# Input normalisation moved from a setup stage of its own into layer 0's projection, and most of the modulation vectors to the last layer's border

## The chip, the cores and the metric

One Trainium2 chip; the program runs on all 8 of its NeuronCores. The time is the device time in microseconds (us) of the slowest core. Each core has five engines that run side by side and wait for each other by semaphores: TensorE (PE; its weight loads are shown as PEld), VectorE (DVE), ScalarE (ACT), GpSimd (POOL) and SyncE (SP), which here issues the DMAs.

## The reference, cut to what matters

The input x is 4096 tokens of 256 values. Two blocks follow each other; only what the change touches is shown.

```python
mod = (_silu(L0_c) @ L0_wmod).reshape(1, 6, 1, -1)
sa, ca, ga, sb, cb, gb = (mod[:, i] for i in range(6))
ga = (2 * (ga >= 0) - 1) * jnp.maximum(jnp.abs(ga), 0.25)      # gb likewise
h = _layernorm(x) * (1 + ca) + sa
x = x + ga * _L0_attn_ref(h, ...)          # 4 layers of linear attention + MLP
h = _layernorm(x) * (1 + cb) + sb
x = x + gb * _L0_ffn_ref(h, ...)           # 8 experts
...                                        # block 2: the same with L1_c, L1_wmod
```

In a layer of `_L0_attn_ref`, K = elu(x Wk + bk) + 1 and Q likewise, KV and Ksum are sums over all tokens, and the attention output is Q KV / (Q Ksum + 1e-6), followed by Wo, two gelus, a layer norm, an MLP (W1, W2) and another layer norm.

So sa and ca of block 1 are needed before the first projection. ga, sb, cb, gb of block 1 and all six vectors of block 2 are needed only after the fourth layer.

## The kernel before, in words

Every core computes the four attention layers for all 4096 tokens and then its own window. `setup` (L234 to L374) runs first and is a block of its own, closed by a barrier over all engines; then comes `layers`.

**setup.** SyncE loads the vectors `prm`, x in 8 tiles of 512 tokens (`xt`, L256, L259, L264), the two modulation matrices `wmod` of 1536 KB each (L257, L260), and the first 1536 columns (Wq, Wk, Wv) of layer 0's weights (`stage_a`, L266). ScalarE makes sc = silu(c) (L288). TensorE forms the modulation vectors with matmuls that have one column as moving operand (L306: 12 chunks of output with 2 matmuls each for either block; block 1's stand ahead of the tiles of x, and block 2's stand in six parts between them). For each tile of x, VectorE measures mean and variance (`bn_stats` L348, `bn_aggr` L352, L355), GpSimd raises the variance to the power -1/2 (`rstd`, L231), VectorE normalises (`xn`, L363), TensorE transposes 8 blocks of 128 x 128 (L143) into PSUM, and ScalarE scales by 1 + ca, adds sa and writes `xcur` (L293). Behind tile 5 ScalarE rounds the staged weights to fp32r (`whi`, L299), and GpSimd makes the remainder (`wlo`, L283).

**Products.** Each fp32 product is made of three fp32r ones: high x high, high x low and low x high (`products`, L122, L123 and L127). VectorE rounds a tile of x (`high`, L1008) into `x_h`, and GpSimd makes `x_l` (L588).

**A layer** has a projection, a border (`prologue`) and a row of turns (one tile of tokens each). The order of the work is written out by hand on each engine. The tiles, called units in the projection, have 256, 384, 384 and six times 512 tokens. For unit u TensorE makes k(u), v(u), q(u), 12 matmuls each. ScalarE makes for keys and queries a relu of the negative and an exp (`negatives` L679, `exponentials` L685), and the positive relu (L692, L700). It also rounds an eighth of the layer's remaining weights per unit (`rest_of_weights`, L715). VectorE sums keys and values (`key_sum` L1030, `value_sum` L1040), closes the query (`minus_one` L1048, `plus_one` L1055) and rounds the tile that is two units ahead (L1008). GpSimd makes the low part of that tile (L588) and of the eighth of the weights (L578). Units 6 to 8 have their keys, values and queries at the end of the projection. PSUM has eight banks; in units 0 to 5, k, v and q turn through three pairs of them, and banks 6 and 7 are free.

**The border of the last layer** (`prologue(3)`): the totals over all tokens are known, VectorE divides, TensorE makes the product with Wo (L881 to L886), two gelus and a sum follow, transposes (L136), statistics, the normalised rows, transposes back (L143), ScalarE writes x_h, and the first turn's products start (L926). Between these TensorE fills its time with transposes of the identity that nobody reads (`keep_busy`, L150): 30, 9, 20 and 9 of them.

```python
pe.wait_ge(*read_of(L, "v", 6))
keep_busy(pe, ps, 0, ident, 30)
...
product_a(L, 0)
keep_busy(pe, ps, 0, ident, 9)
tokens_a(L, 0)
keep_busy(pe, ps, 0, ident, 20)
channels_a(L, 0)
keep_busy(pe, ps, 0, ident, 9)
```

After the last layer's totals (`tot_s`) SyncE loads what the experts stage needs (L564 to L568).

Of the kernel before, what the change touches and what calls it, by code (L numbers as in the profile page):

```python
# [233 lines left out]
def setup(nc, m, io):  # L234

    with ExitStack() as ctx:
        sem = semaphores(nc, ctx)
        sb = lambda n, s, dt=F32: ctx.enter_context(nc.sbuf_tensor(n, s, dt))
        R_X, R_N = 4, 2
        PARTS_1 = 6  # L240
        xt = sb("xt", [P, R_X, NB, D])
        xn = sb("xn", [P, R_N, NB, D])
        stats, mv = (m.stats_a, m.stats_b), (m.mv_a, m.mv_b)
        veps, rstd = (m.veps_a, m.veps_b), (m.rstd_a, m.rstd_b)
        sc = sb("sc", [P, 2 * KC])
        sgn, mag = sb("sgn", [P, 4, KC]), sb("mag", [P, 4, KC])
        wm = m.wide[:].rearrange("p c n -> p (c n)")[:, 0:2 * KC * 6 * D].rearrange("p (l k n) -> p l k n", l=2, k=KC)
        prm_in, wmod_in, x_in = sem("prm_in"), [sem("wmod_in0"), sem("wmod_in1")], [sem("x_in%d" % r) for r in range(R_X)]
        s = named(sem, "su_", "ident_z whi_s silu_s mod_mm mod_cp mod_a mod_b mod_s st ag var rs nm back evac")
        block = ctx.enter_context(nc.Block())  # L250

        @block.sync
        def _(sp):
            x_rows = io["x"].rearrange("(t b p) d -> t p b d", b=NB, p=P)
            sp.dma_start(m.prm[:], io["prm"]).then_inc(prm_in, 16)
            sp.dma_start(xt[:, 0], x_rows[0]).then_inc(x_in[0], 16)  # L256
            sp.dma_start(wm[:, 0], io["wmod"][0]).then_inc(wmod_in[0], 16)  # L257
            for t in range(1, R_X):
                sp.dma_start(xt[:, t], x_rows[t]).then_inc(x_in[t], 16)  # L259
            sp.dma_start(wm[:, 1], io["wmod"][1]).then_inc(wmod_in[1], 16)  # L260
            for t in range(R_X, NT):

                sp.wait_ge(s["nm"], t - R_X + 1)
                sp.dma_start(xt[:, t % R_X], x_rows[t]).then_inc(x_in[t % R_X], 16)  # L264
                if t == R_X:
                    sp.dma_start(m.stage_a[:], io["wl0"][0, :, 0:W_O]).then_inc(m.stage_a_in, 16)  # L266
# [35 lines left out]
        def _(pe):  # L302
# [11 lines left out]
            for t in range(NT):  # L314
# [4 lines left out]
                if 1 <= t <= PARTS_1:  # L319

                    if t == 1:
                        pe.wait_ge(wmod_in[1], 16)
# [2272 lines left out]
```

## Time and profile before

| what | us |
|---|---|
| median of 3 runs | 1464.7 (1464.63 to 1466.09) |
| the profiled execution | 1466.53 |
| its span on the slowest core (core 3) | 1465.0 |
| spans of the 8 cores | 1453.5 to 1465.0 |
| TensorE / VectorE / ScalarE / GpSimd busy, core 3 | 1361.2 / 931.0 / 923.0 / 712.1 |

All times of rows are of core 3 and count from the start of its span. Matmuls are pipelined, so the busy times of neighbours overlap; what one costs is the distance from start to start. The page's 40 slices (36.6 us each) show TensorE at these tenths, the first slice at the left:

```profile
PE   5899999999998999999999999999988899998897
PEclk9699999999999999999999999999998999999799
```

Only the first slice, with setup, is clearly emptier than the rest, and the second, which holds the rest of setup, has the lowest clock.

### The profile page before, as it was taken

How to read it: one execution, taken by the hardware profiler on the slowest of the kernel's cores; microseconds unless marked ns; L12 is line 12 of the kernel's file. 1: busy time of each engine (PE TensorE's matmuls, PEld its weight loads, DVE VectorE, ACT ScalarE, POOL GpSimd, SP SyncE). 2: the span in 40 equal slices, each digit the busy share in tenths (PEclk: the TensorE clock that was granted, in tenths of full speed). 3: DMA queues.
4: the chain of work that ended last, by engine and by line, in shares of the span. 5: the costliest groups of instructions: out<-in, count | busy, mean ns of one | idle time of the engine just before them, and what ended most of it. 6: DMA issues, size and time to landing. Idle time of an engine off the chain costs nothing. (4 is left out here: it accounts for less than half of the span.)

```text
span 1465.0 us, 23839 instructions; the slowest of 8 cores (1453.5 to 1465.0 us)
## 1 busy us (share of the span) xinstructions
PE 1361.2 (93%) x7302; PEld 1173.2 (80%) x7302; DVE 931.0 (64%) x1789; ACT 923.0 (63%) x1530; POOL 712.1 (49%) x555
## 2 busy tenths in 40 slices
PE   5899999999998999999999999999988899998897
PEld 5887888887878988888878888878776887777796
DVE  5568777863677778834686878635743666757431
ACT  1696676665986686576876766657645776647221
POOL 2443565556444655546535565565535584314411
PEclk9699999999999999999999999999998999999799
DMA  7110000000110000000100000000120534230000
GB/s 224 52 54 19 1 1 1 1 1 1 51 37 1 1 1 1 1 0 9 62 19 1 1 1 1 1 1 22 52 98 1 151 116 98 76 115 5 1 1 15
DMA packets 16082, 47.59 MB, mean 32 GB/s; under 512 B 1220, under 2 KB 7244, under 8 KB 13144
## 3 DMA queue, kind: packets, MB, share of 16 engines
q1 hardware_dynamic: 15960, 46.07, 10.3%
q8 instruction: 63, 1.03, 0.3%
q14 instruction: 59, 0.48, 0.1%
HBM read 45.52 MB, written 0.55 MB: 31 GB/s over the span
## 5 line engine op out<-in xcount | busy, mean ns | idle before, releaser
L633 POOL TENSOR_TENSOR h_l<-hf,h_h 128x512 fp32r<-128x512 f32 (+3 forms) x232 | 273.5, 1193 | 150.4 <-ACT h_h L790 150.4
L787 ACT ACTIVATE hf<-ps,prm 128x512 f32<-128x512 f32 (+3 forms) x232 | 148.3, 639 | 223.0 <-PE ps L932 120.7
L926 PE MATMUL ps<-x_h,whi 128*128 128x512 f32 (+3 forms) x464 | 178.3, 387 | 12.1 <-ACT h_h L790 8.1
L960 PE MATMUL ps<-h_h,whi 128*128 128x512 f32 (+3 forms) x464 | 170.9, 371 | 0.0
L961 PE MATMUL ps<-h_h,wlo 128*128 128x512 f32 (+3 forms) x464 | 169.9, 369 | 0.0
L927 PE MATMUL ps<-x_h,wlo 128*128 128x512 f32 (+3 forms) x464 | 169.8, 369 | 0.0
L1128 DVE RECIPROCAL V<-V 128x512 f32<-128x512 f32 (+3 forms) x50 | 150.4, 3013 | 7.0 <-POOL V L606 2.6
L790 ACT ACTIVATE h_h<-ps,prm 128x512 fp32r<-128x512 f32 (+3 forms) x232 | 147.2, 634 | 0.0
L964 PE MATMUL ps<-h_l,whi 128*128 128x512 f32 (+3 forms) x464 | 133.8, 369 | 4.5 <-POOL h_l L633 4.5
L932 PE MATMUL ps<-x_l,whi 128*128 128x512 f32 (+3 forms) x464 | 128.9, 369 | 0.9 <-DVE x_l L1161 0.8
L122 PE MATMUL ps<-x_h,whi 128*128 128x512 f32 (+4 forms) x316 | 116.1, 370 | 5.2 <-DVE x_h L1008 3.0
L123 PE MATMUL ps<-x_h,wlo 128*128 128x512 f32 (+4 forms) x316 | 114.9, 366 | 0.0
L231 POOL TENSOR_TENSOR rstd_b<-veps_b,minus_half 128x4 f32<-128x4 f32 (+2 forms) x38 | 53.4, 1405 | 122.2 <-DVE veps_b L219 89.4
L926 PEld LDWEIGHTS ps<-x_h,whi 128*128 128x128 f32 x464 | 88.2, 190 | 29.2 <-issue 18.3
L612 POOL TENSOR_TENSOR v_l<-V,v_h 128x512 fp32r<-128x512 f32 (+3 forms) x50 | 64.2, 1288 | 77.1 <-ACT v_h L739 77.1
L964 PEld LDWEIGHTS ps<-h_l,whi 128*128 128x128 f32 x464 | 84.9, 189 | 18.8 <-issue 5.3
L960 PEld LDWEIGHTS ps<-h_h,whi 128*128 128x128 f32 x464 | 87.5, 188 | 13.5
L961 PEld LDWEIGHTS ps<-h_h,wlo 128*128 128x128 f32 x464 | 87.6, 189 | 13.1
L927 PEld LDWEIGHTS ps<-x_h,wlo 128*128 128x128 f32 x464 | 88.3, 190 | 10.7
L932 PEld LDWEIGHTS ps<-x_l,whi 128*128 128x128 f32 x464 | 84.1, 188 | 15.6 <-issue 2.3
L127 PE MATMUL ps<-x_l,whi 128*128 128x512 f32 (+4 forms) x316 | 90.3, 367 | 1.4 <-POOL x_l L588 1.4
L588 POOL TENSOR_TENSOR x_l<-xcur,x_h 128x1024 fp32r<-128x1024 f32 (+4 forms) x28 | 60.9, 2182 | 54.6 <-DVE x_h L1008 54.6
(360 smaller groups left out, 3411.3 us busy)
## 6 DMA issues: line engine op xcount, KB each, us to landing
xcur<-in_wmoe SPq DMA_DIRECT2D x9, 1024.0 KB, 6.2
stage_b<-in_wl SPq DMA_DIRECT2D x16, 320.0 KB, 2.9
wide<-in_wmoe SPq DMA_DIRECT2D x5, 1024.0 KB, 5.5
xt<-in_x SPq DMA_DIRECT2D x8, 512.0 KB, 8.8
stage_b<-in_wl SPq DMA_DIRECT2D x16, 256.0 KB, 2.7
xcur<-in_wf SPq DMA_DIRECT2D x4, 1024.0 KB, 8.1
wide<-in_wmod SPq DMA_DIRECT2D x2, 1536.0 KB, 14.0
stage_a<-in_wl SPq DMA_DIRECT2D x4, 768.0 KB, 6.1
```

The lines of the kernel that those rows point to most:

```text
L122: pe.matmul(out, wh, mh, start=start and i == 0, stop=False)
L123: pe.matmul(out, wl, mh, start=False, stop=False)
L633: pool.tensor_tensor(h_l[:, n % R_HH, 0:w], hf[:, n % R_HF, 0:w], h_h[:, n % R_HH, 0:w].bitcast(F32), ALU.subtract).then_inc(s["h_l_s"], 1)
L787: act.activation(hf[:, n % R_HF, 0:w], ps[:, n % R_BANK, 0:w], ACT.Gelu_apprx_tanh, bias=vec(L, "b1", n))
L790: act.activation(h_h[:, n % R_HH, 0:w], ps[:, n % R_BANK, 0:w], ACT.Gelu_apprx_tanh, bias=vec(L, "b1", n)).then_inc(s["h_s"], 1)
L926: pe.matmul(ps[:, n % R_BANK, 0:w], wh, x_h[:, r, k, 0:w], start=k == 0, stop=False)
L927: pe.matmul(ps[:, n % R_BANK, 0:w], wl, x_h[:, r, k, 0:w], start=False, stop=False)
L932: mm = pe.matmul(ps[:, n % R_BANK, 0:w], wpair(W_1, k, FF, n)[0], x_l[:, r, k, 0:w], start=False, stop=k == KC - 1)
L960: pe.matmul(ps[:, 2 + c, 0:w], wh, h_h[:, n % R_HH, 0:w], start=n == 0, stop=False)
L961: pe.matmul(ps[:, 2 + c, 0:w], wl, h_h[:, n % R_HH, 0:w], start=False, stop=False)
L964: mm = pe.matmul(ps[:, 2 + c, 0:w], weight(whi, W_2, n, D, c), h_l[:, n % R_HH, 0:w], start=False, stop=n == FC - 1)
L1128: dve.reciprocal(out, out).then_inc(s["rec_s"], 1)
```

## The change

`setup` goes, with its barrier. Its work is spread over `layers`, with x now cut into the nine tiles of the projection:

- **Loads.** Ahead of layer 0 only the 4 chunks of `wmod` with sa and ca of block 1 are loaded (512 KB), and Wk, Wv, Wq in three pieces. x is staged in `x1` and `V`, three tiles in turn, and its normalised rows in `ga` and `f2`.
- **bring_in**, on each engine, normalises tiles 0 to 2, transposes tiles 0 and 1, and splits Wk, Wv, Wq.
- **Layer 0's projection.** In unit u the tiles of NORMED_IN[u] are measured and normalised on VectorE (`measure_in`, `norm_in`) and those of BROUGHT_IN[u] transposed by TensorE (`channels_in`), written by ScalarE (`evac_in`) and rounded by VectorE. The rounding of layer 0's remaining weights stays with ScalarE.
- **The other 20 chunks** of modulation (40 one-column matmuls) take the place of the last border's keep_busy calls, in steps of 6, 3, 5 and 4 chunks, and 2 more stand behind the first products of the first turn. Their 2560 KB of weights go into free columns of `wide`, loaded once layer 2 no longer reads them. VectorE copies and closes them (`some_columns`, `other_columns`).
- SyncE's loads for the experts wait for the last of these matmuls as well.

```diff
-def setup(nc, m, io):
...
+        rows_of = lambda buf: buf.rearrange("p c n -> p (c n)").rearrange("p (b d) -> p b d", d=D)
+        xt, xn = (rows_of(x1[:, 0]), rows_of(x1[:, 1]), rows_of(V[:])), (yn_a, yn_b)
+        R_X, R_N = len(xt), len(xn)
+        in_stats, in_mv, in_veps, in_rstd = (m.stats_a, m.stats_b), (m.mv_a, m.mv_b), (m.veps_a, m.veps_b), (m.rstd_a, m.rstd_b)
+        BROUGHT_IN = {0: (2,), 1: (3,), 2: (4,), 3: (5, 6), 4: (7,), 5: (8,)}
+        NORMED_IN = {0: (3,), 1: (4,), 2: (5, 6), 3: (7,), 4: (8,)}
+        HEAD_COLUMNS = 2 * KC
+        wm_head = Q[:, :, 3072:3072 + HEAD_COLUMNS * P]
+        wm_rest, wm_last = Q[:, :, 3072:3072 + 4 * KC * P], Q[:, :, 1536:1536 + 6 * KC * P]
+        COLUMNS = [(0, j) for j in range(HEAD_COLUMNS, 6 * KC)] + [(1, j) for j in range(6 * KC)]
+        MOD_STEPS = (6, 3, 5, 4, 2)
+        MOD_BANKS = (1, 3)
...
+            sp.dma_start(m.prm[:], io["prm"]).then_inc(prm_in, 16)
+            rows(0)
+            sp.dma_start(wm_head, io["wmod"][0][:, :, 0:HEAD_COLUMNS * P]).then_inc(wm_in, 16)
+            first_weights(W_K)
+            rows(1)
+            first_weights(W_V)
+            first_weights(W_Q)
+            rows(2)
+            part(0, 0)
+            rows(3)
+            part(0, 1)
+            rows(4)
+            part(0, 2)
+            part(0, 3)
+            rows(5)
+            rows(6)
+            part(0, 4)
+            rows(7)
+            part(0, 5)
+            rows(8)
+            part(0, 6)
+            part(0, 7)
+            next_weights(0)
...
+                    if L == LAYERS - 1 and t == SLOTS - 1:
+                        sp.wait_ge(s["v_s"], KC * g_of(L, 0))
+                        sp.dma_start(wm_rest, io["wmod"][0][:, :, HEAD_COLUMNS * P:]).then_inc(wm_late, 16)
+                        sp.dma_start(wm_last, io["wmod"][1]).then_inc(wm_late, 16)
...
             sp.wait_ge(s["tot_s"], LAYERS)
+            sp.wait_ge(s["mod_mm"], 1 + len(MOD_STEPS))
...
+            def bring_in():
+                norm_in(0)
+                first_low(1, W_K)
+                norm_in(1)
+                first_low(2, W_V)
+                low(0, 0)
+                first_low(3, W_Q)
+                pool.wait_ge(s["w_low"], 3)
+                pool.memset(warm[:], 0.0).then_inc(s["stage_a_free"], 1)
+                norm_in(2)
+                low(0, 1)
+            def project(L, u):
+                if L:
+                    low(L, u)
                 if L and u == 2:
                     norm_b(L - 1, END)
                 if 0 < u < ahead(L)[1]:
                     split_rest(L, u - 1)
+                if L == 0:
+                    for v in BROUGHT_IN.get(u, ()):
+                        low(L, v)
+                    for v in NORMED_IN.get(u, ()):
+                        norm_in(v)
...
+            def bring_in():
+                act.wait_ge(prm_in, 16)
+                act.activation(sc[:], m.prm[:, COL_C:COL_C + 2 * KC], ACT.Silu).then_inc(s["silu_s"], 1)
+                first_high(W_K)
+                act.wait_ge(s["mod_s"], 1)
+                evac_in(0)
+                first_high(W_V)
+                first_high(W_Q)
+                evac_in(1)
+                act.wait_ge(s["nprm_s"], 1)
+                act.wait_ge(s["warm_s"], 1)
...
+                if L == 0:
+                    for v in BROUGHT_IN.get(u, ())[:1]:
+                        evac_in(v)
                 if u in beside(L):
                     queries(L, u)
+                if L == 0:
+                    for v in BROUGHT_IN.get(u, ())[1:]:
+                        evac_in(v)
...
+            def mod_step(i):
+                if i == 0:
+                    pe.wait_ge(wm_late, 32)
+                at = sum(MOD_STEPS[:i])
+                modulation(COLUMNS[at:at + MOD_STEPS[i]], MOD_BANKS[i > 0])
+            def channels_in(t):
+                pe.wait_ge(s["in_nm"], t + 1)
+                if t >= 2:
+                    pe.wait_ge(s["in_evac"], t)
+                to_channels(pe, ps, in_bank(t), xn[t % R_N], TILES[t][1], ident).then_inc(s["in_back"], 1)
+            def bring_in():
+                pe.wait_ge(m.constants, 1)
+                keep_busy(pe, ps, 6, ident, 40)
+                pe.wait_ge(s["silu_s"], 1)
+                pe.wait_ge(wm_in, 16)
+                modulation([(0, j) for j in range(HEAD_COLUMNS)], 3)
+                channels_in(0)
+                channels_in(1)
...
             def project(L, u):
                 if u == 0:
-                    wait(pe, s["stage_a_free"], L)
+                    if L:
+                        pe.wait_ge(s["stage_a_free"], L + 1)
+                    else:
+                        pe.wait_ge(s["w_low"], 1)
                 product_of(L, "k", u)
                 if L and u == 2:
                     channels_b(L - 1, END)
+                early = BROUGHT_IN.get(u, ())[:1] if L == 0 and u else ()
+                if (L, u) == (0, 0):
+                    pe.wait_ge(s["w_low"], 2)
                 if u not in ahead(L):
                     product_of(L, "v", u)
+                for v in early:
+                    channels_in(v)
+                if (L, u) == (0, 0):
+                    pe.wait_ge(s["w_low"], 3)
                 if u in beside(L):
                     product_of(L, "q", u)
+                if L == 0:
+                    for v in BROUGHT_IN.get(u, ())[len(early):]:
+                        channels_in(v)
...
                     product_of(L, "q", early)
                 else:
                     pe.wait_ge(*read_of(L, "v", 6))
-                    keep_busy(pe, ps, 0, ident, 30)
+                    mod_step(0)
                 pe.wait_ge(s["low_s"], PARTS * (L + 1))
                 if late(L):
                     product_a(L, 0)
@@ -909,11 +945,18 @@
                     product_of(L, "q", last, range(1, KC))
                 else:
                     product_a(L, 0)
+                    pe.wait_ge(*read_of(L, "v", 7))
+                    mod_step(1)
+                    tokens_a(L, 0)
+                if late(L):
+                    keep_busy(pe, ps, 0, ident, 20)
+                else:
+                    mod_step(2)
+                channels_a(L, 0)
+                if late(L):
                     keep_busy(pe, ps, 0, ident, 9)
-                    tokens_a(L, 0)
-                keep_busy(pe, ps, 0, ident, 20)
-                channels_a(L, 0)
-                keep_busy(pe, ps, 0, ident, 9)
+                else:
+                    mod_step(3)
...
+                    if n == 0 and ffn == 0 and L == LAYERS - 1:
+                        pe.wait_ge(s["mod_cp"], 3)
...
+                        if L == LAYERS - 1 and j == 0:
+                            pe.wait_ge(s["mod_cp"], 1)
                         first_products()
+                        if L == LAYERS - 1 and j == 0:
+                            mod_step(4)
...
+            def bring_in():
+                measure_in(0)
+                norm_in(0)
+                measure_in(1)
+                head_columns()
+                norm_in(1)
+                high(0, 0)
+                measure_in(2)
+                high(0, 1)
+                norm_in(2)
...
             def project(L, u):
+                if L == 0:
+                    key_sum(L, u)
+                    value_sum(L, u)
+                    for v in BROUGHT_IN[u]:
+                        high(L, v)
+                    for v in NORMED_IN.get(u, ()):
+                        measure_in(v)
+                    query(L, u)
+                    for v in NORMED_IN.get(u, ()):
+                        norm_in(v)
+                    return
...
+                if L == LAYERS - 1:
+                    some_columns()
...
+                if L == LAYERS - 1:
+                    other_columns()
```

## Rows read from the trace of the kernel before

**Rows 1.** The windows view: busy time per engine, granted clock, DMA share, GB/s.

```profile
core 3: us, PE busy (x) PEld busy (x) DVE busy (x) ACT busy (x) POOL busy (x), PEclk, DMA share, GB/s
14.00:24.00 10.00, 10.00 (x48) 10.00 (x49) 6.55 (x26) 0.00 (x0) 2.37 (x2) 1.00 0.94 298
34.00:36.00 2.00, 2.00 (x12) 2.00 (x10) 1.89 (x10) 1.15 (x2) 1.17 (x1) 0.50 0.75 237
66.27:72.82 6.55, 6.55 (x37) 6.27 (x37) 4.33 (x12) 6.10 (x11) 3.14 (x2) 1.00 0.13 41
81.26:89.60 8.34, 8.34 (x37) 6.71 (x36) 5.16 (x11) 7.37 (x11) 3.00 (x2) 1.00 0.38 126
```

**Rows 2.** The timeline, first 16 us: what ended each first wait on data.

```profile
3.67 1.28 ACT L288 ACT_TABLE_LOAD   x1 [3.67 <-DMA prm<-in_prm]
...
8.67 1.41 DVE L348 BATCH_NORM_STATS2 stats_a<-xt 128x6 f32<-128x256 f32 x4 [8.67 <-DMA xt<-in_x]
...
13.81 10.37 PE L306 MATMUL ps<-sc,wide 128*128 128x1 f32 x48 [13.81 <-DMA wide<-in_wmod]
15.21 1.41 DVE L348 BATCH_NORM_STATS2 stats_b<-xt 128x6 f32<-128x256 f32 x4 [4.37 <-DMA xt<-in_x]
```

**Rows 3.** The timeline of TensorE at the end of setup, at k(0)'s second half, k(1) and k(6).

```profile
29.34 1.07 PE L143 MATMUL ps<-ident,xn 128*128 128x128 f32 x8 [0.58 <-ACT xcur L293]
30.24 0.95 PE L306 MATMUL ps<-sc,wide 128*128 128x1 f32 x8
...
34.54 1.71 PE L306 MATMUL ps<-sc,wide 128*128 128x1 f32 x8
...
53.31 0.77 PE L127 MATMUL ps<-x_l,whi 128*128 128x256 f32 x2 [0.70 <-POOL x_l L588]
...
59.66 0.34 PE L122 MATMUL ps<-x_h,whi 128*128 128x384 f32 x1
...
97.99 0.39 PE L122 MATMUL ps<-h_h,whi 128*128 128x512 f32 x1
```

**Rows 4.** The groups by line, first 56 us, shapes kept apart.

```profile
L293 ACT ACTIVATE xcur<-ps,modc 128x512 f32<-128x512 f32 x16 | 11.6, 774 | 31.9 <-PE ps L143 31.9
...
L363 DVE TENSOR_SCALAR xn<-xt,mv_a,rstd_a 128x256 f32<-128x256 f32 x16 | 5.5, 409 | 0.0
...
L231 POOL TENSOR_TENSOR rstd_b<-veps_b,minus_half 128x4 f32<-128x4 f32 x4 | 4.9, 1220 | 15.6 <-DVE veps_b L355 15.6
```

**Rows 5.** The timeline of GpSimd, then of VectorE, in layer 0's projection.

```profile
100.44 2.85 POOL L588 TENSOR_TENSOR x_l<-xcur,x_h 128x1024 fp32r<-128x1024 f32 x1
...
115.92 1.29 POOL L578 TENSOR_TENSOR wlo<-stage_b,whi 128x512 fp32r<-128x512 f32 x1 [1.77 <-ACT whi L715]
...
84.62 1.23 DVE L1055 SCALAR_TENSOR_TENSOR wide<-neg,wide 128x1024 f32<-128x1024 f32 x1 [0.47 <-ACT wide L700]
...
101.36 3.01 DVE L1055 SCALAR_TENSOR_TENSOR wide<-neg,wide 128x1024 f32<-128x1024 f32 x1 [0.33 <-ACT wide L700]
...
113.67 3.36 DVE L1128 RECIPROCAL V<-V 128x256 f32<-128x256 f32 x2 [0.88 <-POOL V L606]
```

**Rows 6.** The timeline of TensorE at the last border.

```profile
1057.84 0.39 PE L881 MATMUL ps<-v_h,whi 128*128 128x320 f32 x1 [2.43 <-ACT v_h L739]
...
1059.17 1.35 PE L886 MATMUL ps<-v_l,whi 128*128 128x320 f32 x4
...
1068.45 0.89 PE L143 MATMUL ps<-ident,ga 128*128 128x128 f32 x6 [2.38 <-DVE ga L224]
1069.28 2.18 PE L150 MATMUL ps<-ident 128*128 128x128 f32 x9
...
1072.59 0.33 PE L927 MATMUL ps<-x_h,wlo 128*128 128x320 f32 x1
```

**Rows 7.** The timeline of SyncE, then of ScalarE, around the end of layer 3.

```profile
1057.32 0.45 SPq L568 DMA_DIRECT2D wide<-in_wl  x1
...
1124.02 2.00 ACT L1420 ACTIVATE we_h<-wide 128x1024 fp32r<-128x1024 f32 x2
```

More of the change, by code:

```diff
@@ L436, in g_of, with in_bank @@
             return NL * L + t
+        def in_bank(t):
+            return 6 if t else 0
         def slot(u):
@@ L551, in _, with rows @@
         def _(sp):
-            for L in range(LAYERS):
-                for t in range(PARTS):
-                    src, at, n = part_of_rest(L, t)
-                    wait(sp, s["low_s"], PARTS * L + t + 1 - SLOTS)
-                    sp.dma_start(src, io["wl0"][L, :, at:at + n]).then_inc(stage_b_in[t % SLOTS], 16)
+            def rows(t):
+                a, w = TILES[t]
+                wait(sp, s["in_nm"], t - R_X + 1)
+                sp.dma_start(xt[t % R_X][:, 0:w // P], io["x"][a:a + w].rearrange("(b p) d -> p b d", p=P)).then_inc(x_in[t % R_X], 16)
@@ new lines, in measure_in @@
+            def measure_in(t):
+                u, nb = t % 2, TILES[t][1] // P
+                dve.wait_ge(x_in[t % R_X], 16 * (t // R_X + 1))
+                wait(dve, s["in_nm"], t - 1)
+                for b in range(nb):
+                    e = dve.bn_stats(in_stats[u][:, b], xt[t % R_X][:, b])
+                e.then_inc(s["in_st"], 1)
+                dve.wait_ge(s["in_st"], t + 1)
+                for b in range(nb):
+                    e = dve.bn_aggr(in_mv[u][:, b], in_stats[u][:, b])
+                e.then_inc(s["in_ag"], 1)
+                dve.wait_ge(s["in_ag"], t + 1)
+                dve.tensor_scalar(in_veps[u][:, 0:nb], in_mv[u][:, 0:nb, 1], 1e-5, None, ALU.add).then_inc(s["in_var"], 1)
@@ new lines, in norm_in @@
+            def norm_in(t):
+                u, nb = t % 2, TILES[t][1] // P
+                wait(dve, s["in_back"], t - R_N + 1)
+                dve.wait_ge(s["in_rs"], t + 1)
+                for b in range(nb):
+                    e = dve.tensor_scalar(xn[t % R_N][:, b], xt[t % R_X][:, b], in_mv[u][:, b, 0:1], in_rstd[u][:, b:b + 1], ALU.subtract, ALU.mult)
+                e.then_inc(s["in_nm"], 1)
+            def bring_in():
[8 more added lines that the diff above has]
+                norm_in(2)
@@ L2522, in build_program @@
         m = shared(nc, ctx)
-        setup(nc, m, io)
         layers(nc, m, io)
```

218 lines of the change are left out of this document (86 added, 132 removed).

## The prediction

> **What bounds it now.** I read the table of engines first: TensorE is busy 93% of the span, so only a stretch in which it is slow or idle can give much. The 40 slices show one at the front. The windows view then prices layer 0's projection, where the work is to go: a unit of 512 tokens takes 8.3 us with TensorE busy throughout, ScalarE 7.4 and VectorE 5.2; a unit of 384 takes 6.6, with 6.1 and 4.3 [rows 1]. TensorE sets the pace there, ScalarE follows closely, and VectorE has 2 to 3 us to spare. The timeline shows that k(0)'s low terms, which mark the true start of the projection, stand at 53.31, k(1) starts at 59.66 and k(6) at 97.99 [rows 3]. Setup itself waits first on data: `prm` at 3.67, x at 8.67, wmod at 13.81 and the second x at 15.21 [rows 2].
>
> **The start.** By issue order 83, 595, 2131 and 2643 KB had been asked for up to the four landings of [rows 2], so from 8.67 on some 300 KB land per us, and the first 595 KB are slower. The new order has cumulated 339 KB at x(0), 851 at the head of wmod, 1107 at Wk, 1491 at x(1), 1747 at Wv, 2003 at Wq, 2387 at x(2). By interpolation that is 6.2, 9.5, 10.4, 11.7, 12.5, 13.4 and 14.5 us. On VectorE, x(1) gates the rest: measuring 3 blocks costs 3 x 0.35 (four in 1.41 [rows 2]) plus aggregation, 1.8 in all, to 13.5; head_columns stands behind it, to 14.0. GpSimd's rstd (1.2 for four values [rows 4], taken as 1.0) ends at 14.5, norm_in(1) (3 x 0.35) at 15.6. TensorE transposes 6 blocks; 8 cost 1.07 at the high clock [rows 3], twice that at the low one, so k(0) starts at about 17.2. ScalarE writes tile 0 until 14.9 and rounds Wv until 15.6 (0.7, as any write of 512 [rows 4]). GpSimd makes Wv's low part until 17.0 (1.3 for 512 [rows 5]) and then tile 0's (half of the 2.4 to 2.9 of a 1024 [rows 5]), until 18.3. The low terms start at 18.4 against 53.31: **-34.9 us**. From there unit 0 goes as before. I bound this by -37 (x(1) lands with less behind it) and -32 (each landing as late as the one after it). nprm, the silu, Wk's split and the 40 new transposes of the identity lie beside these waits, and the loads of layer 0's remaining weights have their data before ScalarE asks: nothing.
>
> **What the projection takes on.** TensorE: tiles 2 to 8 are 54 blocks at 1.07/8 = 0.134 [rows 3], +7.2. ScalarE: per 512 tokens two writes, 1.4 from start to start (2 x 0.774 busy [rows 4]), 7.4 + 1.4 = 8.8 against TensorE's 8.3 + 1.1 = 9.4. VectorE: 4 bn_stats in 1.41 [rows 2], 4 norms as long (0.409 busy each [rows 4], overlapping), and some 0.6 for aggregation, 3.5 per tile, so 5.2 + 3.5 = 8.7. The sums fit under TensorE, but the order doesn't. I walked the queues with these durations. In unit u TensorE does k, v, transposes, q. The transposes need norm_in of the unit before; this stands behind query() on VectorE and rstd on GpSimd (behind the 2.4 to 2.9 us of the tile's low part). query() needs ScalarE's exp of q, q stands behind the transposes, and ScalarE's write of the tile stands ahead of the queries. So each unit's transposes hang on the last unit's.
> - Unit 0: ScalarE's evac_in(2) stands ahead of its queries, but TensorE transposes tile 2 behind q(0). Queries come 2 us late, norm_in(3) ends 2.1 us after v(1).
> - Unit 1: norm_in(4) ends 0.9 us after v(2).
> - Unit 2 (384 wide, 4.3 us of VectorE's own) normalises two tiles, 4.3 + 7.0 = 11.3 against TensorE's 6.6 + 1.1. Its neighbours' slack absorbs some; TensorE waits 1.3 us ahead of tile 5.
> - Unit 3: high(6) waits for evac_in(6), behind queries(3) on ScalarE, and measure_in(7) stands behind it. TensorE waits 3.4 us ahead of tile 7.
> - Unit 4: about even. Unit 5 normalises none.
>
> These waits are 7.7 us. Some ten handovers lie newly on this chain; I charge 1.4 for them, 0.14 each, an estimate that no row prices by itself; the bounds below take it in. Projection: 7.2 + 7.7 + 1.4 = **+16.3**, k(6) at about 79.4 instead of 97.99. Bounds: +9 (the waits vanish in reordering I misjudge) and +24 (each chain 2 us longer). From k(6) on nothing changes.
>
> **The last border.** The 36 matmuls of steps 0 to 3 are no longer than the 68 transposes: 8 one-column matmuls take 0.95 at the high clock and 1.71 at the low one [rows 3]. The 4 of step 4 (0.5 to 0.9) stand where TensorE waits for the first hidden chunk. VectorE's small operations fall into its idle time. Their loads go out when layer 2's values are done, with nothing else in the queue. What is not free is the clock. The granted clock was 0.50, which is 1.2 GHz, when eight took 1.71 [rows 1, 3]. Before that, 48 of them in a row took 10.37 us [rows 2], 0.216 each, the low clock's price throughout, though TensorE never paused. So such matmuls did not lift the clock. At the border it is now high for Wo's first eight products (1057.84 to 1059.17, 0.17 each) and for the transposes (channels_a: 6 blocks in 0.89, tokens_a alike); it is low from 1069.28 (9 in 2.18) to 1072.59 [rows 6]. With the fill gone I expect the low clock over all of it: Wo's twelve products +0.8, two times 6 blocks +0.6 and +0.5, the first turn's products +1.1, **+3.0**. Bounds: 0 and +6 (the first turn takes as long to speed up as unit 0 did, 53.31 to nearly 59.66).
>
> The experts' loads go out some 20 us later, at about 1075 of the old count instead of up to 1057.32; each lands within about 17 us, and the first reader is at 1124.02 [rows 7]. The cover is some 30 us: nothing. If it were gone, each us late would count whole.
>
> **Sum.** -34.9 + 16.3 + 3.0 = -15.6. The profiled execution took 1466.53 us, with a span of 1465.0, and becomes 1450.9. The median of the runs shown is 1.8 below it, 1464.7, so I forecast **1449.1**.
>
> **Rivals.**
> 1. *The one-column matmuls keep the clock as the transposes did.* The border then costs 0: 1449.1 - 3.0 = 1446.1. Against: the 48 in a row above. For: it is one stretch only, and the granted clock reads 1.00 in it [rows 1], which these durations contradict. The Trainium skill, "TensorE: Matmul & The Clock Gate", section "What's actually happening", says that the default state is throttled and activity releases it, which taken plainly includes these matmuls. Chance 0.14.
> 2. *TensorE stays the bound of the projection.* The waits cost 1 instead of 9.1: 1449.1 - 8.1 = 1441. For: the sums by engine. Against: the order above. 0.12.
> 3. *VectorE is held by GpSimd.* plus_one took 3.01 us beside GpSimd's 1024-wide subtraction, 1.23 elsewhere, ending 1.1 us after it [rows 5]. measure_in now comes exactly when GpSimd starts the tile's low part. Were bn_stats and norm held so, six tiles would lose 2.0 each: 1449.1 + 12 = 1461. Against: a reciprocal, one input from SBUF, ran 2 x 1.68 with GpSimd's L578 beside it, as long as without [rows 5], and norm takes 0.41 for 256 beside rstd [rows 4]. The skill's "SBUF — State Buffer", "Who interferes with whom", says that a VectorE instruction with at most one SBUF input outside the 2-port modes does not contend, but that tensor_scalar can enter such a mode; by the first half this rival is worth 0, by the second norm could be held. 0.15.
> 4. *Slower: the low clock stays through layer 0's projection.* The waits in each unit let it fall again and again. Products of units 1 to 5 cost 2 x 6.6 + 3 x 8.3 = 38 more, the transposes 7.2, while 9.1 of waits are covered: 1449.1 + 38 + 7.2 - 9.1 = 1485. It ends above 1464.7 once some 31 of those 60 us run at 1.2 GHz, since each costs half. For: unit 0, 256 wide, took 6.35 us (53.31 to 59.66 [rows 3]), nearly as long as one of 384, so it ran at the low clock. Against: the full units ran at 1.00 [rows 1], and the low clock after the border's wait of 2.4 us ended again at 1072.59 [rows 6]. 0.07.
>
> **How the numbers follow.** My forecast has 0.52, alone 1443 to 1456. The range takes in rivals 2 in part and 3: 1440 to 1459 leaves out the slow case and the outer part of 2 and 3. A measurement of this kernel tells about 0.2% (2.9 us) from no change. Faster by more: 0.52 + 0.14 + 0.12 and most of rival 3, less my doubt about the walk, 0.88; within 0.2%: 0.05; slower: 0.07.
>
> **What would show it.** The low terms of k(0) at 17 to 20 us; k(6) at 77 to 82; TensorE idle before L143 with norm as releaser, longest in unit 4; bn_stats at 0.35 from start to start beside GpSimd's L588; one-column matmuls at 0.21 and Wo's products at 0.27 at the last border. The experts' first read must come as long after layer 3 as before. k(6) before 74 or after 86, or a projection with a clock under 0.8, would make the forecast wrong.

## The result: slower by 13 us, and the profile after

The changed kernel took **1478.58 us** (1478.23 to 1479.82), the one before beside it 1465.2: ratio 1.0092, interval 1.0075 to 1.011. The forecast of 1449.1 missed in size and in sign. (Executions in which one half of the chip ran longer at a lower clock than the other are left out of every comparison; of the kernel of experiment 3 only one is left, so its trace is read on the cores of the undisturbed half.)

The clock is what a reader should see first. Below is the windows view of the changed kernel's slowest core.

```profile
core 1: us, PE busy (x) PEld busy (x) DVE busy (x) ACT busy (x) POOL busy (x), PEclk, DMA share, GB/s
32.00:34.00 2.00, 1.87 (x9) 1.90 (x10) 1.82 (x7) 0.00 (x0) 0.00 (x0) 0.50 0.44 86
...
60.00:80.00 20.00, 13.83 (x57) 11.47 (x58) 13.04 (x33) 10.17 (x15) 7.98 (x4) 0.76 0.19 58
...
100.00:120.00 20.00, 20.00 (x78) 16.65 (x77) 12.55 (x31) 14.48 (x22) 4.71 (x6) 0.81 0.15 47
...
160.00:200.00 40.00, 39.92 (x214) 38.91 (x213) 30.71 (x55) 22.96 (x43) 21.57 (x21) 0.81 0.00 1
...
240.00:300.00 60.00, 60.00 (x291) 49.65 (x291) 47.08 (x77) 38.34 (x61) 34.07 (x26) 0.97 0.00 1
```

Two things are new. Between 30 and 82 us the clock falls four times to 0.50 (1.2 GHz). And from about 86 to 245 us it stands at 0.81, a level between the two that [rows 1] show, with TensorE busy for most of it. I call this **the stretch**. It came on all eight cores of this execution (on cores 6 and 7 it ends at 200 us), and behind k(6), at 95 us, it lies in code that the diff does not touch.

The same program timed again, on two chips, took 1468.86 us (ratio 1.0037, 1.0013 to 1.0061) and 1468.67 us (1.0027, 1.0016 to 1.0037); most of these executions had no stretch. So the change itself costs 3 to 4 us, and the stretch made it 13. Without the stretch the time still lies outside the forecast range of 1440 to 1459. The execution without it, `f1_after_again`, is the one to set beside the kernel before:

```profile
core 1: us, PE busy (x) PEld busy (x) DVE busy (x) ACT busy (x) POOL busy (x), PEclk, DMA share, GB/s
60.00:80.00 20.00, 13.32 (x59) 11.20 (x60) 13.84 (x36) 10.15 (x15) 7.97 (x4) 0.86 0.20 65
...
100.00:120.00 20.00, 18.96 (x85) 15.05 (x84) 15.05 (x32) 16.11 (x26) 6.14 (x8) 1.00 0.17 50
...
160.00:200.00 40.00, 37.64 (x219) 35.41 (x218) 31.27 (x52) 26.70 (x50) 21.96 (x21) 1.00 0.00 1
```

ScalarE's table loads are good landmarks, since each stands at one place of the program. The table gives starts on the slowest core of each execution (3, 1 and 1):

| landmark | before | without the stretch | with it (first timing) |
|---|---|---|---|
| k(0), low terms | 53.31 | 18.39 | 17.74 |
| k(6) | 97.99 | 95.11 | 95.28 |
| table load after the projection | 115.79 | 112.90 | 114.85 |
| table load ahead of the last border | 1047.04 | 1044.93 | 1057.92 |
| table load after layer 3's turns | 1121.57 | 1125.82 | 1137.87 |
| last table load | 1386.73 | 1388.62 | 1398.42 |
| the execution | 1466.53 | 1468.41 | 1478.23 |

The start gained what was forecast, 34.9 us (35.6). By k(6) all but 2.9 (2.7) was spent: the projection took on 32.0 us (32.9) instead of 16.3. The last border and the turns behind it cost 6.4 (5.4) instead of 3.0. Where the stretch came, the distance to the kernel before grew by 13.6 between k(6) and the last border; without it, by 0.8.

**Where the projection lost it.** TensorE's timeline in the execution without the stretch; the brackets give the idle time ahead and what ended it.

```profile
18.39 0.77 PE L127 MATMUL ps<-x_l,whi 128*128 128x256 f32 x2 [0.33 <-POOL x_l L523]
...
32.51 1.26 PE L143 MATMUL ps<-ident,f 128*128 128x128 f32 x8 [3.40 <-DVE f L1096]
...
45.11 1.94 PE L143 MATMUL ps<-ident,ga 128*128 128x128 f32 x8 [3.70 <-DVE ga L1096]
...
60.61 1.94 PE L143 MATMUL ps<-ident,f 128*128 128x128 f32 x8 [4.33 <-DVE f L1096]
...
65.88 1.04 PE L143 MATMUL ps<-ident,ga 128*128 128x128 f32 x8
...
78.58 1.94 PE L143 MATMUL ps<-ident,f 128*128 128x128 f32 x8 [6.07 <-DVE f L1096]
...
91.40 1.07 PE L143 MATMUL ps<-ident,ga 128*128 128x128 f32 x8 [0.65 <-DVE ga L1096]
```

The waits sit where the prediction put them, but they are 3.4, 3.7, 4.3, 6.1 and 0.7 us instead of 2.1, 0.9, 1.3, 3.4 and nothing: 18.2 in all instead of 7.7. After three of the five, eight transposes take 1.94, not the 1.07 of [rows 3], so TensorE's clock had fallen. VectorE's timeline shows why:

```profile
29.73 2.52 DVE L1096 TENSOR_SCALAR f<-x,mv_b,rstd_b 128x256 f32<-128x256 f32 x4
...
37.41 0.69 DVE L1125 CAST x_h<-xcur 128x1024 fp32r<-128x1024 f32 x1 [2.86 <-PE ps L127]
...
42.23 2.59 DVE L1096 TENSOR_SCALAR ga<-x,mv_a,rstd_a 128x256 f32<-128x256 f32 x4
...
50.85 0.69 DVE L1125 CAST x_h<-xcur 128x1024 fp32r<-128x1024 f32 x1 [3.74 <-PE ps L127]
...
60.27 1.37 DVE L1096 TENSOR_SCALAR ga<-x,mv_a,rstd_a 128x256 f32<-128x256 f32 x4
...
70.58 0.69 DVE L1125 CAST h_h<-xcur 128x1024 fp32r<-128x1024 f32 x1 [3.67 <-ACT xcur L627]
```

high(u+2) (L1125) rewrites the slot that q(u) reads, so it waits for the end of q(u). Behind it on VectorE stand the measuring, the query and the normalising for the next transposes; q(u+1) stands behind those transposes on TensorE. So each unit's high() starts only when q(u) ends, and q(u+1) only after the work behind that high(): a closed ring over two engines, whose length sets the pace of the projection. The normalising also takes 2.52 to 2.59 for four blocks and only 1.37 at 60.27.

**The last border**, same execution:

```profile
1044.93 1.28 ACT L756 ACT_TABLE_LOAD   x1
...
1049.92 2.75 PE L822 MATMUL ps<-sc,wide 128*128 128x1 f32 x24
...
1055.74 0.61 PE L917 MATMUL ps<-v_h,whi 128*128 128x320 f32 x1 [3.06 <-ACT v_h L733]
...
1059.07 2.56 PE L822 MATMUL ps<-sc,wide 128*128 128x1 f32 x12
...
1063.11 4.26 PE L822 MATMUL ps<-sc,wide 128*128 128x1 f32 x20
...
1067.88 1.49 PE L143 MATMUL ps<-ident,ga 128*128 128x128 f32 x6 [0.51 <-DVE ga L224]
...
1069.30 3.57 PE L822 MATMUL ps<-sc,wide 128*128 128x1 f32 x16
...
1072.74 0.61 PE L969 MATMUL ps<-x_h,whi 128*128 128x320 f32 x1
...
1076.08 1.70 PE L822 MATMUL ps<-sc,wide 128*128 128x1 f32 x8
```

Step 0 has 6 chunks of 2 matmuls and shows x24, step 3 has 4 chunks and shows x16: a float32 matmul of one column is **two** records. I had read x8 as eight matmuls. Step 3 therefore takes 3.57 us, not 1.7, and ends about where the first product starts (1069.30 + 3.57 = 1072.87 against 1072.74): it is on the path. Wo's products follow each other by 0.27 (1056.14, 1056.40), against 0.17 in [rows 6]. On this core the first turn's products stay at 0.27 until 1081; on core 3 of the same execution they are at 0.15 from 1074 on, and the border and its turns take 78.17 there against 80.89 here. All eight cores lie near one of these two numbers.

### The profile page after: what moved, and what is told of

The parts are those of the page before. It is cut to its first block and busy times, and to the rows that moved or that the text cites. A ratio compares the mean times of both kernels' runs of the same rounds, so it can differ in the third digit from the quotient of the medians.

```text
span 1476.7 us, 23810 instructions; the slowest of 8 cores (1465.2 to 1476.7 us)
## 1 busy us (share of the span) xinstructions
PE 1373.5 (93%) x7274; PEld 1183.0 (80%) x7274; DVE 942.1 (64%) x1787; ACT 926.5 (63%) x1534; POOL 711.3 (48%) x559
## 5 line engine op out<-in xcount | busy, mean ns | idle before, releaser
L969 PE MATMUL ps<-x_h,whi 128*128 128x512 f32 (+3 forms) x464 | 181.3, 393 | 11.3 <-ACT h_h L784 7.0
L970 PE MATMUL ps<-x_h,wlo 128*128 128x512 f32 (+3 forms) x464 | 173.3, 376 | 0.0
L122 PE MATMUL ps<-x_h,whi 128*128 128x512 f32 (+4 forms) x316 | 119.6, 382 | 2.6 <-DVE neg L1147 2.6
L578 POOL TENSOR_TENSOR v_l<-V,v_h 128x512 fp32r<-128x512 f32 (+3 forms) x50 | 64.1, 1286 | 78.2 <-ACT v_h L733 78.2
L1009 PEld LDWEIGHTS ps<-h_l,whi 128*128 128x128 f32 x464 | 86.2, 192 | 18.8 <-issue 5.0
```

Of the source, the lines that this page charges most:

```text
L122: pe.matmul(out, wh, mh, start=start and i == 0, stop=False)
L969: pe.matmul(ps[:, n % R_BANK, 0:w], wh, x_h[:, r, k, 0:w], start=k == 0, stop=False)
L970: pe.matmul(ps[:, n % R_BANK, 0:w], wl, x_h[:, r, k, 0:w], start=False, stop=False)
L1009: mm = pe.matmul(ps[:, 2 + c, 0:w], weight(whi, W_2, n, D, c), h_l[:, n % R_HH, 0:w], start=False, stop=n == FC - 1)
```

## The experiments

Each kernel was timed in three rounds beside the kernel before on the same chip.

**1. The ring taken apart.** VectorE's order in layer 0 becomes key_sum, measure_in, value_sum, norm_in, query, high; GpSimd takes rstd ahead of the tile's low part.

```diff
                     key_sum(L, u)
+                    for v in NORMED_IN.get(u, ()):
+                        measure_in(v)
                     value_sum(L, u)
+                    for v in NORMED_IN.get(u, ()):
+                        norm_in(v)
+                    query(L, u)
                     for v in BROUGHT_IN[u]:
                         high(L, v)
-                    for v in NORMED_IN.get(u, ()):
-                        measure_in(v)
-                    query(L, u)
-                    for v in NORMED_IN.get(u, ()):
-                        norm_in(v)
```

> The changed kernel with one order altered: in layer 0's projection VectorE measures the next tile behind key_sum, normalises it behind value_sum, and does query() and then high() last; GpSimd makes rstd ahead of the tile's low part. No operation is added or taken away. Theory A (TensorE's waits ahead of its transposes come from the order of VectorE's queue: high waits for q(u), and measuring, query and norm stand behind it): the waits of 3.4, 3.5, 4.3, 6.1 and 0.4 us are gone, k(6) starts at 70 to 75 us instead of 95.3. Theory B (VectorE is simply overloaded): k(6) stays above 88. For the granted clock of 0.81 from about 85 to 250 us: theory P (it follows from the pauses of TensorE in the projection) expects 1.00 there and a time of 1436 to 1452; theory S (it follows from the earlier start, the early transposes of the identity or anything else of the change) expects 0.81 again and 1455 to 1466.

Measured: **1450.5 us** in three executions and 1458.7 in a fourth with the stretch; ratio 0.991, 0.9869 to 0.995. TensorE no longer waits ahead of the transposes, and they run fast; the last row is k(6), the DVE row the normalising:

```profile
28.79 1.39 DVE L1096 TENSOR_SCALAR f<-x,mv_b,rstd_b 128x256 f32<-128x256 f32 x4 [0.40 <-POOL rstd_b L231]
...
30.71 1.03 PE L143 MATMUL ps<-ident,f 128*128 128x128 f32 x8
...
38.80 1.03 PE L143 MATMUL ps<-ident,ga 128*128 128x128 f32 x8
...
75.61 0.47 PE L122 MATMUL ps<-h_h,whi 128*128 128x512 f32 x1
```

k(6) stands at 75.61, 19.5 us earlier with the same work; over the eight cores it is 74.1 to 75.6 against 92.4 to 95.6. So the order of the two queues made all that the projection lost beyond the forecast. Two things went with it at once, though: the ring, and the slow normalising, which takes 1.38 to 1.39 here. Experiment 7 takes away the second alone.

**2. The border filled again.** The changed kernel with filling matmuls (18, 4, 10, 1) behind the pieces of modulation.

> The changed kernel with transposes of the identity added behind the modulation steps of the last border (18, 4, 10 and 1 of them). Theory C (one-column matmuls do not hold TensorE's clock, and the border lost 5.7 us by the low clock, 1068.7 to 1093.1 against 1057.8 to 1076.6): the clock is high again in most of the border, the stretch from Wo's first product to the first W2 product falls from 24.4 to 19 to 21 us, and the time by 3 to 6 us against the changed kernel. Rival (the added matmuls and VectorE's small operations take the time): the stretch stays at 24 or grows. The 0.81 stretch after layer 0's projection stays as it is, since nothing ahead of the last border is touched.

Measured: 1478.05, ratio 1.0097 (1.0081 to 1.0113), border and turns 79.6 us (1056.98 to 1136.56) against 79.95. From Wo's first product to the first W2 product it took 23.7 us on six cores and 21.1 and 22.0 on two, against 22.6 to 25.3 in the changed kernel, so theory C's 19 to 21 did not come. The windows of its slowest core show why:

```profile
core 6: us, PE busy (x) PEld busy (x) DVE busy (x) ACT busy (x) POOL busy (x), PEclk, DMA share, GB/s
1068.00:1076.00 8.00, 7.07 (x56) 6.86 (x55) 5.38 (x11) 2.20 (x4) 1.25 (x3) 0.92 0.01 2
1076.00:1093.00 17.00, 17.00 (x76) 16.51 (x77) 8.65 (x13) 6.28 (x13) 5.56 (x6) 0.54 0.14 37
```

The 18 filling matmuls ahead of Wo's products lift the clock there; behind the later pieces, which stay in place, it falls back.

**3. Thin matmuls in the border before.** The kernel before with one-column matmuls in place of its filling there.

```diff
-                    keep_busy(pe, ps, 0, ident, 30)
+                    fill(L, 30, 12)
```

> The kernel before, with the last border's transposes of the identity replaced by as many one-column matmuls as the change has there (12, 6, 10 and 8), nobody reads them. Nothing of layer 0 is touched. Theory C: the border alone costs 3 to 6 us, 1468 to 1471, with the low clock through it. Rival (the border's loss in the changed kernel comes from the modulation's own work on VectorE, its copies and the step behind the first products): within 1 us of the kernel before. Layer 0 keeps a clock of 1.00 from 60 us on.

The one execution left took 1468.98 us, against 1465.5 for the kernel before. Border and turns took 77.7 to 79.4 us on the four cores read (before: 74.2 to 75.2), with the same rows ahead of the first product as above:

```profile
1062.08 4.24 PE L902 MATMUL ps<-ident 128*128 128x1 f32 x20
...
1066.83 1.49 PE L143 MATMUL ps<-ident,ga 128*128 128x128 f32 x6 [0.50 <-DVE ga L224]
...
1068.24 3.57 PE L902 MATMUL ps<-ident 128*128 128x1 f32 x16
```

So one-column matmuls alone, without loads or modulation, cost 3 to 5 us: at 0.21 a record they keep TensorE busy and leave the clock low.

**4. Pauses in the kernel before**: TensorE waits for the value sums ahead of q(1) to q(4).

> The kernel before, in which TensorE waits in units 1 to 4 of layer 0's projection for value_sum of the same unit before it starts q(u): four pauses of 2 to 4 us, with setup as it was. Theory P (pauses bring on the 0.81 clock): a granted clock of 0.81 for some 150 us behind the projection, costing 10 to 15 us beside the 12 to 18 us of the pauses themselves, 1487 to 1498. Theory S: the clock returns to 1.00 after each pause, and the time is 1475 to 1483.

Measured: 1483.73 without the stretch and 1496.5 to 1497.7 in three executions with it. It looked like proof that pauses cause the stretch. The second time, on another chip (`g4_old_pauses_again`):

> The kernel before with pauses ahead of q in units 1 to 4, again, now beside the changed kernel. Theory P: undisturbed 1482 to 1485 us, and more runs with a stretch at 0.81 (1493 to 1498 us) than the kernel before has. Theory L: as few as the kernel before, since a pause only thins the load.

Measured: 1486.62, 1484.2 to 1488.4, **no stretch in four executions**. Pauses of 3.2 to 4.1 us in four units, which cost some 20 us in all, do not bring it by themselves.

**5. Without the filling at the start.**

```diff
-                keep_busy(pe, ps, 6, ident, 40)
```

> The changed kernel without the 40 filling matmuls at its start (the first head modulation then starts at a low granted clock). Theory P (the 0.81 stretch of the clock behind the projection comes from the projection's stop-and-go): the start gets up to 1 us longer or stays, k(0) low terms at 17.7 to 18.7, the pauses ahead of the transposes stay (3.4, 3.5, 4.3, 6.1 us), the granted clock is 0.81 from about 85 to 250 us on most cores, and the time is 1477 to 1480 us. Theory S (it comes from the dense start): no stretch at 0.81, windows from 100 to 240 us at 1.00, and 1463 to 1468 us.

Measured: 1468.79 (1.0028, 1.0017 to 1.0039) and no stretch in nine. That matched theory S, and I nearly took it. The control was missing: the changed kernel had not run on that chip. So both ran side by side:

> The changed kernel itself once more, as the control for the two kernels beside it on the same chip. Theory S (the start's filling together with the stop-and-go brings the stretch at 0.81, whatever the chip): 1477 to 1480 us, granted clock 0.81 from about 90 to 240 us. Rival (it is the chip: another one has no stretch with the same program): 1464 to 1468 us, with the clock at 1.00 from 90 us on.

> The changed kernel without the 40 filling matmuls at its start, again, now beside the changed kernel itself. Theory S: 1466 to 1470 us with no stretch at 0.81, 9 to 12 us below the changed kernel on this chip. Rival (the chip decides): within 2 us of the changed kernel.

Measured: 1468.86 with the filling, 1469.25 (1.0037, 1.0015 to 1.0059) without it, the stretch in 2 of 9 and in 4 of 10 executions. Theory S fell. The filling earns nothing that these runs can measure (without the stretch the kernel lacking it is 0.8 us faster on this chip), and it is not the cause.

**6. The pauses filled** with transposes of the identity (24, 26, 34, 48, 4).

> The changed kernel with TensorE's waits ahead of the transposes of units 1 to 4 filled by matmuls on the identity (24+26, 34, 48 and 4 of them), the waits themselves as before. Theory P: the transposes take 1.03 us instead of 1.94 for eight, q's matmuls 0.23 instead of 0.43, so k(6) comes 4 to 7 us earlier than 95.28 (88 to 91), the granted clock behind the projection stays 1.00, and the time is 1460 to 1468 us. Theory S (the stretch at 0.81 comes from the start or from the load as a whole, a continuous load making it likelier): k(6) earlier by as much, the stretch stays, 1472 to 1475 us. A third, that filling costs as much as it brings because VectorE is late anyway: k(6) at 93 to 96.

> The changed kernel with the pauses ahead of the transposes filled, again, now beside the changed kernel. Theory L (a denser TensorE in the first 85 us makes the stretch at 0.81 likelier): more runs with the stretch than the changed kernel has beside it; undisturbed 1460 to 1462 us. Theory P (the pauses make it likelier): fewer runs with it; undisturbed the same 1460 to 1462 us.

Measured: 1460.8 (1460.7 to 1461.6) and 1459.8 (1459.2 to 1460.9) without the stretch, the latter 8.7 us under the changed kernel beside it; with all executions the ratios are 1.0018 (0.9986 to 1.0051) and 0.9975 (0.9951 to 0.9999). In the first of the two timings k(6) is at 86.2 to 88.1 over the cores, some 7 us earlier: the waits stay, but the work behind them runs at the high clock. So the low clock is worth some 7 of the 32 us. The stretch came in 4 of 7 and in 2 of 5; the other altered kernels on the same chips, the control included, had it in 0 of 9, 0 of 10 and 1 of 9, and in 1 of 8, 4 of 10 and 0 of 4. Core 5 with it, then core 7 of the same execution:

```profile
core 5: us, PE busy (x) PEld busy (x) DVE busy (x) ACT busy (x) POOL busy (x), PEclk, DMA share, GB/s
60.00:80.00 20.00, 19.24 (x117) 16.65 (x116) 15.25 (x40) 12.99 (x20) 11.02 (x6) 0.98 0.30 78
80.00:90.00 10.00, 9.80 (x45) 8.13 (x44) 6.83 (x14) 7.59 (x12) 4.99 (x4) 0.81 0.12 34
```

```profile
core 7: us, PE busy (x) PEld busy (x) DVE busy (x) ACT busy (x) POOL busy (x), PEclk, DMA share, GB/s
60.00:80.00 20.00, 19.26 (x118) 16.61 (x117) 15.02 (x38) 13.12 (x20) 11.28 (x6) 1.00 0.31 68
80.00:90.00 10.00, 9.19 (x47) 7.45 (x46) 7.30 (x15) 8.06 (x13) 5.18 (x4) 1.00 0.14 34
```

On core 5 it follows 20 us in which TensorE hardly paused, so theory P is out as a whole explanation; core 7 was as busy and did not have it.

**7. The normalising unlocked.** GpSimd's split of weights waits until VectorE has normalised.

```diff
+                    if L == 0 and u - 1 in NORMED_IN:
+                        pool.wait_ge(s["in_nm"], NORMED_IN[u - 1][-1] + 1)
```

> The changed kernel in which GpSimd's split of the rest of a unit in layer 0's projection waits for the normalising of the unit ahead. Theory of the lock (VectorE's normalising is stretched by GpSimd's operation beside it): norm takes 1.37 to 1.40 for four instead of 2.52 to 2.59 in units 1 to 4, each pause ahead of the transposes is 1.0 to 1.3 us shorter, and k(6) comes 3 to 5 us earlier (90 to 92); the time is 1473 to 1476 us if the stretch at 0.81 stays. Rival (the lock is only where the time is shown; GpSimd's work then arrives late for q's or k's low terms): k(6) at 95 or later, 1478 us or more.

Measured: 1461.05 (0.9978, 0.9968 to 0.9987), k(6) at 88.32, 6.8 us earlier. The row of GpSimd lies beside the normalising in the changed kernel and behind it here; first the changed kernel, then this one:

```profile
29.35 2.52 DVE L1096 TENSOR_SCALAR f<-x,mv_b,rstd_b 128x256 f32<-128x256 f32 x4
...
29.22 1.54 POOL L513 TENSOR_TENSOR wlo<-stage_b,whi 128x640 fp32r<-128x640 f32 x1
```

```profile
29.74 1.38 DVE L1098 TENSOR_SCALAR f<-x,mv_b,rstd_b 128x256 f32<-128x256 f32 x4
...
31.33 1.56 POOL L513 TENSOR_TENSOR wlo<-stage_b,whi 128x640 fp32r<-128x640 f32 x1 [1.69 <-DVE f L1098]
...
31.38 1.06 PE L143 MATMUL ps<-ident,f 128*128 128x128 f32 x8 [2.48 <-DVE f L1098]
```

The lock is real, 1.1 to 1.2 us in each of four units. A shorter pause also lets some transposes keep the clock (1.06 here), so the gain is more than the lock. With the ring left in place k(6) is at 85.3 to 88.3 over the cores, against 74.1 to 75.6 in experiment 1: the larger part of that gain is the ring's.

> The changed kernel in which GpSimd's split waits for the normalising, again, now beside the changed kernel itself. Theory (the unlocked normalising takes 7 to 9 us out of the projection, and its shorter pauses also keep the stretch at 0.81 away): 1459 to 1463 us, no stretch. Rival (the chip decided on the stretch): 7 to 9 us below the changed kernel whatever the clock does.

Measured beside the changed kernel (1468.86): 1461.0 (1460.5 to 1461.8) in the four executions without the stretch, which came in 5 of 9; with all of them the ratio to the kernel before is 1.0000 (0.9972 to 1.0028). So unlocking does not keep it away either.

**8. The old border's filling, modulation moved into the turns.** Six chunks and 18 filling matmuls ahead of the products, then 9, 20, 9; the other 14 chunks two at a time between tokens of the last turns. Once on top of experiment 1, once alone.

> The kernel of e1_norm_ahead with the last border's old filling matmuls (18, then 9, 20, 9) and only six of its twenty chunks of modulation ahead of the products; the other fourteen go two at a time between the tokens of the last layer's turns. Theory B (the one-column matmuls between the border's steps, at 0.24 to 0.43 us each as two records and at granted clock 0.50, cost 4 to 6 us): from the last border's table load to the turns' 76 to 78 us instead of 80.9, and 1446 to 1449 us. Rival (the same matmuls cost the same wherever they stand, 28 records at 0.11 to 0.21): 79 to 81 us, and 1450 to 1451 us.

> The changed kernel with the border of e8_ahead_border_old_fill alone: six chunks of modulation and 18 filling matmuls ahead of the products, then 9, 20 and 9 as before, the other fourteen chunks between the tokens of the last layer's turns. Theory B (the pieces of modulation between the border's steps cost it): from the last border's table load to the turns' 77.5 to 79 us instead of 80.9, and 2 to 3 us off the changed kernel's undisturbed time: 1465 to 1467 us. Rival (nothing, as the turns pay for the moved pieces in the changed kernel's own order): 80.5 us or more, and the same time.

Measured: on top of experiment 1 **1448.4** without the stretch (1447.1 to 1449.8; ratio 0.9903, 0.9878 to 0.9927), border and turns 78.17 on its slowest core against 80.88 on that of experiment 1. Alone 1467.4 without the stretch (1464.9 to 1469.6) against 1468.4; with all executions 1.0038 (1.0011 to 1.0065). Border and turns alone are 78.2 to 80.6 over the cores against 78.1 to 80.9. The chain of the first:

```profile
1042.31 2.35 PE L150 MATMUL ps<-ident 128*128 128x128 f32 x20
...
1047.04 0.89 PE L143 MATMUL ps<-ident,ga 128*128 128x128 f32 x6 [2.38 <-DVE ga L224]
...
1047.86 1.20 PE L150 MATMUL ps<-ident 128*128 128x128 f32 x9
...
1053.77 0.95 PE L822 MATMUL ps<-sc,wide 128*128 128x1 f32 x8
...
1055.55 0.95 PE L822 MATMUL ps<-sc,wide 128*128 128x1 f32 x8
```

From Wo's first product to the first W2 product these two kernels take 19.5 to 20.7 us over the cores, the changed kernel 22.6 to 25.3 and the kernel before 18.8 to 19.1: with its filling the border is nearly as fast as before. Seven pieces of 0.95 in the turns, where TensorE has no gap, then cost most of it again. The rival had the larger part of the truth: these matmuls cost their own time nearly wherever they stand. The border's low clock costs up to 2.7 us on top, the distance between the two groups of cores above; in the time of the whole kernel the gain is 1 us alone, within the spread of its executions, and 2 us on top of experiment 1, between two chips.

**9. The best of them**: experiments 1 and 8 without the filling at the start.

> The kernel of e8_ahead_border_old_fill without the 40 filling matmuls at its start. Theory S: the first products start 0.5 to 1.0 us later, no core shows the stretch at 0.81 in any run, 1447 to 1450 us. Rival (the filling earns more than that): 1451 us or more.

Measured: **1447.9 us** (1447.4 to 1448.3), ratio 0.9877 (0.9853 to 0.9901), no stretch in four. It beats both kernels, by 18 us the one before.

**Counting the stretch**, a control of the changed kernel included:

> The changed kernel itself, a third time, as the control for the three kernels beside it. From f1_after_again: 1467.5 to 1469.5 us where no core shows the stretch at 0.81, 1477 to 1480 us where one does; how many runs do depends on the chip, and this run counts them.

Measured: 1468.67; without the stretch 1468.4 (1467.1 to 1468.8), with it 1473.2, in 1 of 8. Executions in which some core's mean granted clock was under 0.963:

| kernel | with the stretch, by chip | sum |
|---|---|---|
| before | 1 of 7, 0 of 25, 0 of 20, 2 of 19 | 3 of 71 |
| the change | 4 of 4 (first timing), 2 of 9, 1 of 8 | 7 of 21 |
| ring taken apart (1, 8, 9) | 1 of 4, 1 of 9, 0 of 4 | 2 of 17 |
| no filling at the start | 0 of 9, 4 of 10 | 4 of 19 |
| pauses filled | 4 of 7, 2 of 5 | 6 of 12 |
| normalising unlocked | 0 of 10, 5 of 9 | 5 of 19 |
| border filled (2); old filling (8, alone) | 4 of 4; 4 of 10 | 8 of 14 |
| before, with pauses | 3 of 4, 0 of 4 | 3 of 8 |

It mostly takes the cores in pairs (0 and 1, 2 and 3, and so on), and costs most of these executions 5 to 14 us, since the slowest core counts. The limit of 0.963 is a choice: two of the three of the kernel before are at its edge (0.959 and 0.962) and cost 4 and 1 us. The executions of the kernel before beside the first timing, none above 1466.1 us, are not in the table. The change makes the stretch more frequent than in the kernel before, also when the first timing and the first runs of experiments 1 to 4 are left out: in what was timed later, on three chips, the kernels built on the change had it in 23 of 90, the kernel before in 2 of 64. Which property does it was not found. **This stays open.** Neither pauses, nor the start's filling, nor the chip explains the table alone. Theory L, that a denser TensorE makes it likelier, fits the filled pauses (6 of 12), but not the kernels without the ring, whose TensorE is dense as well (2 of 17).

## Why the prediction was wrong, step by step

- **The start, -34.9**: right, 53.31 to 18.39 (17.74 in the first timing).
- **The projection, +16.3: the step that failed.** It came to +32.0. The 7.2 for transposes assumed the high clock; L143's rows above and the six blocks of tile 2 (0.85) sum to some 10. The waits, 7.7, were 18.2. The walk let measure_in and query run as soon as their data was there, and wrote "query() needs ScalarE's exp of q" without asking what high(u+2) ahead of them waits for. It waits for q(u)'s last product (2.9 and 3.7 us of VectorE's idle time in units 1 and 2), which closes the ring. The bound of +24 did not hold it. Only for unit 3 did I see the like, with the wait for evac_in(6); it measured 3.67. The remaining 4 us, against 1.4 forecast, are products at the low clock behind each wait, and handovers. The prediction's own sign of being wrong, k(6) after 86, came.
- **Rival 3 (held by GpSimd), 0.15**: half right. Normalising was held, 1.2 us in each of four units, by split_rest, not by the tile's low part; bn_stats was not (1.40 for four beside GpSimd's low part). The Trainium skill, "SBUF — State Buffer", "Who interferes with whom", names tensor_scalar among the operations that can enter a 2-port mode and contend. By that the trace agrees, and experiment 7 shows it: 2.52 against 1.38.
- **Rival 4 (slower, low clock in the projection), 0.07**: the right sign. Its mechanism was there, but in pieces: 0.76 and 0.86 in the windows from 60 to 80, not 0.50 throughout. It is a part of the 15.7 us that the projection missed, some 7 us by experiment 6, not the 36 beyond the forecast that I priced.
- **Rivals 1 and 2** didn't occur: one-column matmuls left the clock low, and TensorE was not the bound.
- **The last border, +3.0**: it was +6.4 on the slowest core and +3.6 on others. The mechanism held (0.27 from start to start for Wo's products, 0.21 per one-column record). The mis-sized term is the pieces' own time: records counted as matmuls gave half of it, and step 3's 3.57 us lies on the path. On the slowest core the first turn's products then stayed at 0.27 until 1081, where before they were fast again after 1.5 us.
- **The experts' loads, 0**: right; the first read came 2.45 us after layer 3's table load, as before. The part from layer 3's end to the last table load took 2.4 us less than before, for which I have no cause; it hides as much of the loss.
- **Unforeseen**: the stretch. It added 10 us to the first timing, and no term of the forecast stood for it.

## What to carry to other kernels

When work is inserted into a queue, write down for every instruction that stands ahead of it what it waits for, slot reuse above all, and look for a ring over two engines; the sums by engine cannot show one. Moving the inserted work ahead of the one instruction that waits longest was worth some 18 us here (1450.5 against 1468.8, both without the stretch). And before a clock effect is given a cause, run the unchanged kernel beside it on the same chip: a result that fitted in nine of nine executions fell to its control.

## What the runs showed of the hardware

- A granted clock of 0.81 that lasted 110 to 160 us in the first timing, mostly shared by pairs of cores; 38 executions here have it by the measure of the table. Matmuls of 512 columns took 0.43 in it where they take 0.40 at 1.00. The Trainium skill, "TensorE: Matmul & The Clock Gate", "Seeing it yourself", tells of a limiter that brings a whole die to 13/16 (81.2%) while three or more of its cores run dense matmuls. The level agrees; but here all eight cores run densely at 1.00 for most of the time, and the level comes in pairs of cores and ends under the same load.
- A one-column float32 matmul is two records of 0.21 at the low clock and 0.12 at the high one (x20 in 4.26, x24 in 2.75), and 48 such records in a row did not raise it (10.37 us, [rows 2]).
- VectorE's tensor_scalar with two per-partition operands is held by a GpSimd subtraction beside it (four in 2.52 instead of 1.38).
